# Nine diffusion steps on TensorE: the edge counts change from the operand that stands still to the one that streams

### What is the reference?

```python
row = concatenate([edge_index[0], arange(N)]); col = concatenate([edge_index[1], arange(N)])
dinv = segment_sum(ones, col) ** -0.5
norm = dinv[row] * dinv[col]
t_norm = softmax(t, axis=0)                          # 10 x 128
def step(h): return segment_sum(norm[:, None] * h[row], col)
hs = [step applied 1, 2, ... 9 times to x]
y = t_norm[0] * x + einsum('kf,knf->nf', t_norm[1:], hs)
out = relu(y @ init_weight + y @ root_weight + bias)   # and x + out is returned
```

### What was edited?

The operands change places. The state is split into two float32r parts, high and low (float32r is a 32-bit type that TensorE takes at reduced precision), and these stand still as weights of 128x128. The counts stream by them, 3136 destination columns in seven runs of 448: of each pair of neighbouring bf16 counts, the odd one is read where it lies, as the upper half of a 32-bit word, and the even one is copied by ScalarE or VectorE in turn into a ring of eight float32r tiles. For the lower half of a word not to count, all counts are kept scaled by 2^-110, and the scale is taken back where they are used. The sums come out with features on partitions and nodes along the columns. The input is therefore turned once (25 matmuls with a diagonal) and kept in DRAM; after each step VectorE adds the weighted input to the sums, TensorE turns them back with 25 transposes, and ScalarE and VectorE write the two parts of the next state. The last block of 64 nodes has both parts in one weight tile.

The first and last six source blocks of a step are taken range by range, so that the turning of one range runs beside the products of the next. In the last step the output product takes the sums as they are. The ones on the diagonal, for each node's loop to itself, go into the stored counts in an early stage, with 25 operations on VectorE and one more store.

```diff
@@ layer 0: counts are made at a small scale; layer 1 takes it back
-                        e.activation(first.of(C, j), windows_in(j)[:, 1:, 0:WIN], ACT.Copy).then_inc(l0_counted, 1)
+                        e.activation(first.of(C, j), windows_in(j)[:, 1:, 0:WIN], ACT.Copy, scale=SMALL).then_inc(l0_counted, 1)
...
+                for b in range(NB):
+                    x = e.scalar_tensor_tensor(loops[:, b, :], identb, SMALL, C[:, b, b * P:(b + 1) * P], ALU.mult, ALU.add)
+                x.then_inc(loops_made, 1)
...
+                e.dma_start(own, at(loops_at, [NB, P // 2])).then_inc(adj_saved, 16)
+                e.wait_ge(adj_saved, ADJ)
@@ diffusion, TensorE
-                    for sb in range(first, last):
...
-                        x = e.matmul(acc[:, 0:w], C[:, sb, db * P:(db + 1) * P], old[:, sb, 0:w], start=(sb == 0), stop=(sb == LAST))
+                    for j in range(parts):
+                        weight = U_parts[:, sb * 2 * D + j * D:sb * 2 * D + (j + 1) * D]
+                        start, stop = sb == order[0] and j == 0, sb == order[-1] and j == parts - 1
+                        for i, r in enumerate(ranges):
...
+                            if r < 3:
+                                w0 = sb * NP // 2 + d0 // 2
+                                e.matmul(banks[:, 2 * r, 0:HALFW], weight, C_odd[:, w0:w0 + HALFW], start=start, stop=stop)
+                            if j == 0:
+                                e.wait_ge(d_even_act if by_act(n) else d_even_dve, evens[n])
+                            if r < 3:
+                                x = e.matmul(banks[:, 2 * r + 1, 0:HALFW], weight, tile(n), start=start, stop=stop)
+                            else:
+                                x = e.matmul(banks[:, 6, 0:w], weight, tile(n)[:, 0:w], start=start, stop=stop)
...
+                def turn(s, t):
...
+                        x = e.transpose(turned_in(bank, q, rows), turned_sum(r)[:, c0:c0 + rows], ident)
@@ diffusion, ScalarE (high) and VectorE (low, summed); each also copies every second tile of even counts, five ahead
+                        e.activation(u_part(b, 0, rows), turned_in(bank, q, rows), ACT.Copy, scale=rows_of(dinv2l, b, rows)[:, b:b + 1]).then_inc(d_hi, 1)
...
+                    e.wait_ge(d_hi, NB * (s + 1) + b0 + n)
...
+                        e.scalar_tensor_tensor(u_part(b, 1, rows), turned_in(bank, q, rows), rows_of(dinv2l, b, rows)[:, b:b + 1], u_high(b, rows),
+                                               ALU.mult, ALU.subtract).then_inc(d_split, 1)
...
+                        e.scalar_tensor_tensor(two[:, :, 1], two[:, :, 1], tn[:, k:k + 1], banks[:, 2 * r, 0:HALFW], ALU.mult, ALU.add)
+                        e.scalar_tensor_tensor(two[:, :, 0], two[:, :, 0], tn[:, k:k + 1], banks[:, 2 * r + 1, 0:HALFW], ALU.mult, ALU.add).then_inc(d_summed, 1)
...
+                for n in range(-8, COUNT):
+                    if 0 <= n + AHEAD < COUNT and not by_act(n + AHEAD):
+                        into, counts = even_counts(e, n + AHEAD)
+                        e.tensor_copy(into, counts).then_inc(d_even_dve, 1)
```

More of the change, by code:

```diff
@@ L6 @@
 F32, BF16 = mybir.dt.float32, mybir.dt.bfloat16
+F32R = mybir.dt.float32r
 I32, U32, I16 = mybir.dt.int32, mybir.dt.uint32, mybir.dt.int16
@@ L28 @@
 CW = NB * NP // 2
+SMALL, LARGE = 2.0 ** -110, 2.0 ** 110
 class Stage:
@@ L151, in at, with rounded @@
             return v
+        def rounded(name, word, columns):
+            return nc.alloc_sbuf_tensor_at(name, [P, columns], F32R, offset=arena_at + 4 * word)
         def dram(name, shape, dt=F32):
@@ L485, in build @@
         CUTS = [0, 5, 10, 15, 20, NB]
-        ADJ = 16 * (len(CUTS) - 1)
+        PIECES_SAVED = 16 * (len(CUTS) - 1)
+        ADJ = PIECES_SAVED + 16
+        loops_made = sem("loops_made")
+        loops_at = 51200
         NLOW = 12
@@ L2171, in build @@
         t_loaded, t_less, t_exp, t_norm, t_spread, t_made = (sem(f"t_{k}") for k in ("loaded", "less", "exp", "norm", "spread", "made"))
[L2172 to L2186, removed]
+        d_scales = sem("d_scales")
+        d_rows_in = [sem(f"d_rows_in{k}") for k in range(2)]
+        d_rows_kept, d_diagonal, d_tx, d_mm, d_turned, d_summed = (sem(f"d_{k}") for k in ("rows_kept", "diagonal", "tx", "mm", "turned", "summed"))
+        d_hi, d_split, d_even_act, d_even_dve = (sem(f"d_{k}") for k in ("hi", "split", "even_act", "even_dve"))
+        HALFW = 448
+        RANGES = [(0, 2 * HALFW), (2 * HALFW, 2 * HALFW), (4 * HALFW, 2 * HALFW), (6 * HALFW, HALFW)]
+        TILES = 8
+        tiles_at = -(-(tables_at + 32) // P) * P - 32
+        turned_at = tiles_at + TILES * HALFW
+        U_at = turned_at + 2 * 2 * HALFW
+        UW = (NB - 1) * 2 * D + D
+        scales_at = U_at + UW
+        tb_at = tables_at + 2 * NB * 3 * D // 2 + 2 * NB + 10 * D
+        tn_at = tb_at + STEPS * D
+        TB = at(tb_at, [STEPS, D])
+        tn, tm = at(tn_at, [STEPS]), at(tn_at + STEPS, [2])
+        space3 = Space(at, scales_at, tb_at + (STEPS - 1) * D)
+        sdeg, dinv, dinvl, dinv2l = (space3.get([NB]) for _ in range(4))
+        Wr = space3.get([D])
         Y = at(tables_at, [NB, D])
+        counts = nc.alloc_sbuf_tensor_at("counts", [P, CW], F32, offset=arena_at)
+        C_odd, C_even = counts[:, :].bitcast(F32R), counts[:, :].bitcast(BF16).rearrange("p (b d) -> p b d", d=NP)
+        T_even = rounded("counts_even", tiles_at, TILES * HALFW)
+        U_parts = rounded("u_parts", U_at, UW)
         def weights_t(begin, bank, room):
@@ L2228, in build, with part_at, u_part, u_high @@
         assert N - LAST * P <= HALF
-        def parts_of(u, sb):
+        def part_at(sb, j):
             if sb < LAST:
[L2233 to L2240, removed]
+                return slice(0, P), sb * 2 * D + j * D
+            return slice(j * HALF, (j + 1) * HALF), sb * 2 * D
+        def u_part(sb, j, rows=HALF):
+            p, w = part_at(sb, j)
+            return U_parts[p if sb < LAST else slice(p.start, p.start + rows), w:w + D]
+        def u_high(sb, rows=HALF):
+            return u_part(sb, 0, rows)
+        def rows_of(v, sb, rows=HALF):
+            return v if sb < LAST else v[0:rows]
         PIECES = [(23, 24), tuple(range(0, 18, 2)), tuple(range(1, 18, 2)) + (22,), (18, 19), (20, 21)]
         SOURCES = PIECES[1] + PIECES[2] + PIECES[0] + PIECES[3] + PIECES[4]
-        PARTS = [(0, 9, 2), (9, 21, 3), (21, 23, 4), (23, 25, 5)]
-        def layer2_end(begin):
+        RETURNED = {sb: j for j, piece in enumerate(PIECES) for sb in piece}
+        class Ends:
+            def __init__(self):
+                self.landed = (48, 16, 32, 16, 16)
+            def wait(self, e, sb):
+                j = RETURNED[sb]
+                e.wait_ge(self.back[j].sem, self.back[j].at(self.landed[j]))
+        def layer2_end(begin, ends):
             room = Space(at, tables_at, keep_end)
@@ L2275, in sp @@
                 e.dma_start(X1, blocks(x_rows)).then_inc(x_in.sem, 16)
-                e.dma_start(CF[:, words(23, 24)], adj_rows[:, words(23, 24)]).then_inc(back[0].sem, 16)
+                e.dma_start(counts[:, words(23, 24)], adj_rows[:, words(23, 24)]).then_inc(back[0].sem, 16)
                 for p in (0, HALF):
-                    e.dma_start(CF[p:p + HALF, words(24, 25)], adj_rows[0:HALF, words(24, 25)]).then_inc(back[0].sem, 16)
+                    e.dma_start(counts[p:p + HALF, words(24, 25)], adj_rows[0:HALF, words(24, 25)]).then_inc(back[0].sem, 16)
                 for g, (b0, n) in enumerate(spans[:-1]):
@@ L2464, in dve @@
                 scales(NS - 1)
-                for u in UU:
-                    e.memset(u[HALF:, LAST, D:2 * D], 0.0)
-                for n in range(NB + 1):
-                    if n < NB:
-                        rest(n)
-                    if n:
-                        low(n - 1)
-                    if n == 9:
-                        loops(0)
-                        loops(1)
-                    if n == 21:
-                        loops(2)
-                loops(3)
-                loops(4)
@@ new lines, in build, with visits, diffusion, turned_sum @@
+        LAG = 6
+        END = NB - LAG
+        def visits():
+            plan = []
+            for s in range(STEPS - 1):
+                order = SOURCES if s == 0 else tuple(range(NB))
+                if s:
+                    plan += [(s, sb, (r,)) for r in range(4) for sb in order[:LAG]]
+                plan += [(s, sb, (0, 1, 2, 3)) for sb in order[LAG if s else 0:END]]
+                plan += [(s, sb, (r,)) for r in range(4) for sb in order[END:]]
+            return plan
+        def diffusion(begin, ends):
+            VISITS = visits()
+            PIECE = [(s, sb, r) for s, sb, ranges in VISITS for r in ranges]
+            FULL = 4 * NB
+            FIRST = [sum(len(v[2]) for v in VISITS[:i]) for i in range(len(VISITS))]
+            COUNT = len(PIECE)
+            AHEAD = 5
+            assert COUNT == FULL * (STEPS - 1)
```

(219 more changed lines are left out.)

326 lines of the change are left out of this document (85 added, 241 removed).

### What did one profiled run look like?

How to read it: one execution, slowest core, us unless ns; L and a number is a source line. 1 busy time by engine, 2 the same in 40 slices (tenths; PEclk the granted TensorE clock), 3 DMA queues, 4 the chain that set the end, 5 groups by cost and what they waited for, 6 DMA issues and landing times.

```text
span 2879.5 us, 57047 instructions
## 1 busy us (share of the span) xinstructions
PE 2576.6 (89%) x15146; PEld 1897.1 (66%) x15146; DVE 1615.2 (56%) x6530; ACT 987.2 (34%) x4923; POOL 1413.9 (49%) x1668
## 2 busy tenths in 40 slices
PE   3877777885599999998999999987999999999998
PEld 2555555553499999995777777774666666666665
DVE  5655655885456556544655666486444444444432
ACT  3666766663233333332433444372000000000000
POOL 3777777300777777715777777323222222222210
PEclk9856656796555555559988988898999999999999
DMA  3233233312443444414444444254000000000011
GB/s 88 63 118 120 65 119 120 104 39 66 108 106 105 107 108 111 130 28 123 111 107 109 109 111 108 71 180 175 18 17 18 17 17 17 17 18 17 17 35 41
DMA packets 200221, 227.28 MB, mean 79 GB/s; under 512 B 63279, under 2 KB 163320, under 8 KB 199640
## 3 DMA queue, kind: packets, MB, share of 16 engines
q0 software_dynamic: 50176, 131.74, 16.6%
q1 hardware_dynamic: 138974, 86.45, 10.0%
q10 hardware_dynamic: 10746, 5.37, 0.6%
HBM read 183.92 MB, written 39.48 MB: 78 GB/s over the span
## 4 chain that ended last, share of the span: by engine, by line
PE 72%; issue 8%; DVE 6%; POOL 5%; DMA 4%; ACT 3%; ACTq 1%; DVEq 0%; SPq 0%; POOLq 0%
PE banks L2626 30%; PE banks L1712 6%; POOL arena L222 5%; PE banks L1654 5%; PE banks L1713 5%; PE banks L1715 3%; PE banks L1718 3%; PE banks L723 2%; PE banks L930 2%; PE banks L726 2%; PE banks L1716 1%; DMA arena<-gat_table,arena 1%; PE banks L1670 1%; DMA arena<-h_table,arena 1%; PE banks L750 1%
## 5 line engine op out<-in xcount | busy, mean ns | idle before, releaser
L2626 PE MATMUL banks<-arena 128*128 128x384 bf16 (+1 forms) x5475 | 879.8, 324 | 0.0
L2626 PEld LDWEIGHTS banks<-arena 128*128 128x128 bf16 x5475 | 535.4, 98 | 342.1
L222 POOL DMA_INDIRECT arena<-value_table,arena x392 | 396.5, 1011 | 309.2 <-DMA ed_table<-arena 190.1
L222 POOL DMA_INDIRECT arena<-gat_table,arena x392 | 390.8, 997 | 198.9 <-issue 93.5
L222 POOL DMA_INDIRECT arena<-h_table,arena x392 | 375.4, 958 | 119.5 <-issue 87.2
L2609 POOL TENSOR_TENSOR arena<-arena 128x128 f32<-128x128 f32 x225 | 102.9, 457 | 647.2 <-DVE arena L2683 638.6
L2677 DVE TENSOR_REDUCE arena<-banks 128x128 f32<-128x384 f32 x225 | 125.3, 557 | 364.0 <-PE banks L2626 357.1
L2667 ACT ACTIVATE arena<-arena 128x128 bf16<-128x128 f32 (+1 forms) x200 | 61.9, 310 | 731.0 <-DVE arena L2683 731.0
L723 PE MATMUL banks<-arena 128*128 128x425 bf16 x392 | 197.3, 503 | 90.2 <-ACT arena L779 83.4
L726 PEld LDWEIGHTS banks<-arena 128*128 128x128 f32 x784 | 210.2, 291 | 74.3 <-issue 66.9
L1654 PE MATMUL banks<-arena 128*128 128x256 bf16 (+1 forms) x967 | 257.2, 363 | 1.7 <-DVE arena L2221 1.7
(11 more groups left out here) (295 smaller groups left out, 4489.7 us busy)
## 6 DMA issues: line engine op xcount, KB each, us to landing
adj_rows<-arena SPq DMA_DIRECT2D x5, 4000.0 KB
arena<-adj_rows SPq DMA_DIRECT2D x2, 7200.0 KB, 21.6
arena<-h_rows SPq DMA_DIRECT2D x225, 64.0 KB, 1.7
arena<-ed_table SPq DMA_DIRECT2D x784, 0.5 KB
arena<-h_table,arena POOLq DMA_INDIRECT x392, 2.5
arena<-value_table,arena POOLq DMA_INDIRECT x392
arena<-gat_table,arena POOLq DMA_INDIRECT x392
arena<-adj_rows SPq DMA_DIRECT2D x2, 1600.0 KB, 6.1
```

What stands on the lines that cost most here:

```text
L222: return e.indirect_dma_start(into, None, table, bass.IndirectOffsetOnAxis(ap=index.bitcast(U32), axis=0))
L2626: x = e.matmul(acc[:, 0:w], C[:, sb, db * P:(db + 1) * P], old[:, sb, 0:w], start=(sb == 0), stop=(sb == LAST))
```

### How fast was the old version?

| what | before |
|---|---|
| median of three runs | 2887.47 us |
| profiled execution, its own time | 2881.25 us |
| its span, from the first to the last instruction | 2879.5 us |
| mean granted TensorE clock | 0.807 of full speed |
| busy share: TensorE, VectorE, GpSimd, ScalarE | 89%, 56%, 49%, 34% |
| share of the chain that ended last: the diffusion's matmuls (line 2626) | 30% |

### What happened to the run time?

The edit saved 7.7% of the run time.

The kernel took 2666.17 us, the median of ten runs (2659.26 to 2673.55), against 2886.91 us before in the same comparison: a ratio of 0.9231, 95% interval 0.9205 to 0.9257. The profiled execution took 2670.93 us with a span of 2669.2 us, 210.3 us less than the span before.

A forecast was written before the change was run, and what follows sets the result against it. TensorE's streamed columns bound the diffusion: 576 us of matmuls, 24 of transposes, 6 of small products, 40 of waiting and a few at the tail make about 655 instead of 912; 2887 - 257 + 8, about 2640 us, range 2590 to 2740.

The forecast's parts named there:

- The time goes by streamed columns: Diffusion: TensorE alone bounds it, one column per cycle; a step streams 154,000 columns instead of about 237,000.
- A float32r matmul of 448 columns at 187 ns: Diffusion: if float32r streams one column per cycle, 3087 matmuls of 448 columns take 187 ns each, together 576 us.
- The forecast's way to a slower kernel: Diffusion: float32r at two cycles per column, 373 ns a matmul, 1152 us, kernel about 3200 us; slower by over 1%: 0.12.
- 200 transposes, 24 us: Diffusion on TensorE: 200 transposes at 0.12 us each add 24 us.
- 25 small products, 6 us: Diffusion on TensorE: 25 small products add about 6 us.
- 5 us of waiting at each of eight turns from step to step, 40 us: Ends of diffusion steps: sums, turning and splitting crowd there, so TensorE waits 5 us at each of eight turns, 40 us.
- A few us more at the tail: Tail of the kernel: it gains a few us in time.
- 8 us given back in layer 1: Layer 1: the extra store and the diagonal give back about 8 us of the gain.

### Why was the prediction right, and where it was not?

The main cause of the gain: TensorE streams a third fewer columns, because the state now has two parts in float32r (a 32-bit type that TensorE takes at reduced precision) instead of three in bf16, and float32r streams nearly as fast as bf16: 205 ns for 448 columns, where bf16 takes 189. The diffusion fell from 912 to 694 us and the kernel from 2886.91 to 2666.17 us. With the new order kept but three passes in bf16, the kernel took 2910.96 us, no less than before the change; with the new order and two passes in plain float32 it took 4338.98 us, at 752 ns a matmul. Both are needed: two passes, and the type.

The forecast of 2640 us was 26 us low and inside its range of 2590 to 2740. It gave the diffusion 655 us, 39 us too little. Its terms, one by one:

- **The time goes by streamed columns: held.** With 384 instead of 448 columns, and as many matmuls and weight loads, the pace of a matmul went from 205 to 175 ns, in proportion, and the kernel to 2599.13 us.
- **A float32r matmul of 448 columns at 187 ns: mis-sized.** It measured 205 ns, so 3087 matmuls make 632 us and not 576: 56 us, the largest miss of the forecast. The estimate took over the pace of bf16, and that as one column per cycle; bf16 itself took 189 ns for 448 columns, so that 8 of the 56 us were missing there already. The forecast's way to a slower kernel, two cycles a column for every 32-bit operand, did not come about; plain float32 took two records for each matmul and four cycles a column.
- **200 transposes, 24 us: held; 25 small products, 6 us: half of them were left out.** In the middle of the stage two matmuls with four transposes between them take 0.85 us from start to start, which leaves 0.44 us for the four, 22 us for 200. The forecast took its 0.12 us for one from a row of weight loads; it is 0.11 us. There are 50 small products, the 25 that turn the input and the 25 of the output, with two records of 0.11 us each: 11 us.
- **5 us of waiting at each of eight turns from step to step, 40 us: too much.** TensorE idled 1.0 us in 80 in the middle of the stage, about 8 us in eight turns. VectorE's copy of 448 took 0.39 us, not the 0.6 us that the forecast took from operations on PSUM. That the order of the last and first six source blocks, range by range, gives VectorE and ScalarE enough time is argued and not shown, as no run took that order out. With the copies of even counts left out the idle time was still 0.3 us in 80, and the kernel took 2660.19 us, within the spread of the runs with them (2659.26 to 2673.55).
- **A few us more at the tail: too little, and for a reason that was not seen.** In the last step the rows that are added to the output are loaded into the place of used weight tiles. The last matmul that had to be done with these tiles started at 2622.15 us, but the load was issued only at 2631.92 us, because its queue waited 9.3 us more for the second group of output products. VectorE waited 10.4 us for the load, with the next copy behind that wait in its order, and TensorE stopped for 6.8 us. From 2638.7 to 2648.9 us, after 4.6 us without a matmul, the granted clock was 0.50 of full speed. Leaving the copies out only moved the halt to VectorE's next sum (8.2 us). An earlier load was not tried, so what it would give is not shown.
- **8 us given back in layer 1: not settled.** Before the 25 operations that add the diagonal to the counts, VectorE waits 11.1 us for a store, and they take 5 us; its row sums begin 13.6 us later and the next stage 10.1 us later, and 11.4 to 13.7 us later in four further kernels that share this code. At the diffusion 6.0 us of it seem left, but the five kernels with the same code ahead of it began it anywhere from 1958.5 to 1987.8 us, and the kernel before at 1958.2 us, so this scatter hides the price. No run took the diagonal out.

The two larger misses, 56 us too little for the matmuls and some 32 us too much for the turns, went opposite ways, so that the total came so close is in part luck. The other 15 us lie at both ends of the stage: in the middle a step took 74.4 us, the first took 81.4 and the last 88.7. The first step has the 25 products that turn the input and 14 matmuls at the lower clock, at 373 ns instead of 205; the last has the halt and the slow stretch.

The Trainium skill, page "FP8 and Floating Point Precision", section "TensorE Precision Notes", says that true FP32 takes four passes through the array, and that reduced-precision FP32 reads the 4-byte value and truncates it. The run in plain float32 agrees: 752 ns are close to four times the 189 ns of bf16. The Trainium skill, page "TensorE: Matmul & The Clock Gate", section "Back-to-back issue gap", gives an isolated matmul N / 2.4 + 2.5 ns, which makes an estimate of 189 ns for 448 columns, and says that in a stream of large matmuls this counts too much. The stream of bf16 matmuls took 189 ns here all the same, the figure of the isolated matmul, and float32r took 205 ns; in both the measurement decides.

### What carries over to other kernels?

When TensorE is busy without a gap, count the columns that it streams: a split into fewer parts of a wider type pays by the number of passes it saves, provided that the type streams near one column a cycle, and exchanging which operand stands still saves nothing by itself. Measure the pace of the new type from the starts of matmuls in a steady stretch, since a 10% difference there was worth more here than all waits between steps. Follow each load both ways: to everything that its queue waits for before it is issued, which here was more than its place needed, and to the engine that waits for it in order, as other work behind that wait stops too.

### What did the runs show of the hardware that was not expected?

- Float32r streamed 448 columns in 205 ns and 384 in 175 ns at the full clock: 2.19 columns a nanosecond at both sizes, where bf16 reached 2.37 (189 ns for 448). It changed by less than 1 ns when ScalarE's and VectorE's copies were gone.
- At the lower clock level the same float32r matmuls took 373 ns, just 448 / 1.2, so the extra time shows only at 2.4 GHz. Plain float32 at the full clock keeps close to four cycles a column (752 ns) as well. What limits float32r at the full clock stays open: columns, weight load, copies and clock were told apart, but reading 4-byte values at full pace was not measured by itself.
- VectorE's copy of every second bf16 value into 448 float32r values took 0.39 us, ScalarE's 0.58 us.
